# Spline coefficients stacked as high and low parts over 128 rows, and work around units 14 to 31 reordered

## The diff under test

The high part and the low part of the coefficients now lie in one tile of 128 rows: rows 0 to 63 hold the high parts of two row blocks of 32, rows 64 to 127 their low parts, and `phi` is repeated to match. One product then takes the place of two. A tile holds two row blocks where it held three, so twelve tiles take the place of eight: one for gate and up of each chunk, and one for down of each two chunks. ScalarE still rounds the tile (all 128 rows), VectorE now subtracts (rows 64 to 127, in place of GpSimd's 96 rows), and six tiles are rotated, two of them in the storage of `la`. Around this, the order of steps in units 17 to 31 and behind them is changed on all engines; the ring's order of banks is not.

```diff
+TILES = 3 * PAIRS // 2
+def tile_of(p, w):
+    return 3 * (p // 2) + (1 if w == 2 else 2 * (p % 2))
...
-        phi = sb("phi", [P, 3, P], F32R)
+        phi = sb("phi", [P, 2, P], F32R)
...
-        coef = sb("coef", [96, 2 * CHUNK])
-        coef_hi = [sb("coef_hi", [96, 2 * CHUNK], F32R), la[:, 0:2 * CHUNK]]
-        coef_lo = [sb("coef_lo", [96, 2 * CHUNK], F32R), la[:, 2 * CHUNK:4 * CHUNK]]
+        coef = sb("coef", [P, 2 * CHUNK])
+        own = [sb(f"stacked{n}", [P, 2 * CHUNK], F32R) for n in range(2)]
+        stacked = [own[0], la[:, 0:2 * CHUNK], own[1], own[0], la[:, 2 * CHUNK:4 * CHUNK], own[1]]
...
             def spline_weights(p, w):
-                pe.wait_ge(coef_ready, p + 1)
+                t = tile_of(p, w)
+                pe.wait_ge(coef_ready, t + 1)
                 bank = claim("spline", p, w)
-                pe.matmul(bank[:, :], phi[0:96, w, :], coef_hi[p % 2][:, :], start=True, stop=False)
-                pe.matmul(bank[:, :], phi[0:96, w, :], coef_lo[p % 2][:, :], start=False, stop=True
+                pe.matmul(bank[:, :], phi[:, p % 2 if w == 2 else w, :], stacked[t % 6][:, :], start=True, stop=True
                           ).then_inc(blk_full, 1)
...
# TensorE, behind the loop of units
+            spline_weights(7, 0)
             scores(29)
-            spline_weights(7, 0)
             turn_probs(28)
+            out_project(27)
+            probs_v(28)
             values(15, 0)
-            probs_v(28)
-            out_project(27)
...
             y_to_tokens(0)
             scores(31)
             turn_probs(30)
+            keep_busy(8, claim("gate", 0))
+            probs_v(30)
             out_project(29)
-            probs_v(30)
-            keep_busy(8, claim("gate", 0))
+            turn_probs(31)
             x2_to_features(0)
-            turn_probs(31)
...
+            keep_busy(8, claim("gate", 3))
+            down(0)
             gate_up(3)
-            down(0)
             gate_up(4)
+            gate_up(5)
             down(1)
+            gate_up(6)
             down(2)
-            gate_up(5)
-            keep_busy(14, wo_bank[0])
-            gate_up(6)
+            down(3)
             gate_up(7)
-            down(3)
+            y_to_tokens(1)
             down(4)
-            y_to_tokens(1)
+            down(5)
             keep_busy(12, claim("gate", IB))
-            down(5)
...
# ScalarE
+            def high_coef(t):
+                act.wait_ge(coef_made, t + 1)
+                if t in (1, 4):
                     wait_block(act, "lora", WO, PAIRS - 1)
+                elif t % 3 == 1:
+                    wait_block(act, "spline", 2 * (t // 3) - 3, 2)
+                elif t > 2:
+                    wait_block(act, "spline", 2 * (t // 3) - 2 + (t % 3 > 0), 1)
+                copy(stacked[t % 6][:, :], coef[:, :], ACT.Copy).then_inc(coef_hi_ready, 1)
...
             gate_tanh(1)
             norm_apply_act(2, 1)
+            gate_tanh(2)
             inner_high(0)
             inner_high(1)
-            gate_tanh(2)
+            exp_add_k(2)
+            exp_keep(2)
+            exp_add_k(3)
+            exp_old(2)
+            exp_keep(3)
+            inner_high(2)
+            exp_new(2)
             gate_tanh(3)
-            exp_new(2)
-            exp_add_k(2)
-            exp_add_k(3)
-            exp_keep(2)
-            inner_high(2)
-            exp_old(2)
...
# VectorE
+            def low_coef(t):
+                dve.wait_ge(coef_hi_ready, t + 1)
+                part = stacked[t % 6][64:128, :]
+                low(part, coef[64:128, :], part).then_inc(coef_ready, 1)
...
             first_stats(1)
+            set_exts(3)
+            inner(1)
             norm_apply(2, 1, 0)
-            inner(1)
             scan_top(2)
             make_gap(2)
-            set_exts(3)
             scan_top(3)
             make_gap(3)
             inner(2)
-            inner(3)
             scan_bb(2)
             scan_aa(2)
+            scan_aa(3)
+            scan_bb(3)
+            inner(3)
             inner(4)
-            scan_bb(3)
-            scan_aa(3)
             invert_den(2)
+            invert_den(3)
+            inner(5)
             make_y(2)
-            inner(5)
-            invert_den(3)
             make_y(3)
...
# GpSimd
-            def low_coef(p):
-                pool.wait_ge(coef_hi_ready, p + 1)
-                gp.tensor_tensor(coef_lo[p % 2][:, :], coef[:, :], coef_hi[p % 2][:, :].bitcast(F32), ALU.subtract
-                                 ).then_inc(coef_ready, 1)
...
             inner_low(0)
             inner_low(1)
-            make_new_v(2)
             make_add_v(2)
             make_add_v(3)
-            inner_low(2)
             old_den(2)
             old_num(2)
+            inner_low(2)
             add_den(2)
+            old_den(3)
+            make_new_v(2)
+            add_den(3)
+            make_new_v(3)
+            old_num(3)
             inner_low(3)
...
```

More of the change, by code:

```diff
@@ L318, in stash_o, with load_tile @@
                              .bitcast(F32)).then_inc(stashed_o[n % 2], 16)
[L320 to L323, removed]
+            def load_tile(t):
+                wait_for(sp, coef_made, t)
+                sp.dma_start(knot_rows[:, :], knots[t, :, :]).then_inc(got_knots, 16)
+                sp.dma_start(spline_tab[:, :], spline[t, :, :]).then_inc(got_tab, 16)
             def load_piece(p):
@@ L354, in _ @@
                     load_v(n + 2)
-            for p in range(PAIRS):
-                load_spline(p)
+            load_tile(0)
+            load_piece(0)
+            load_tile(1)
+            for p in range(1, PAIRS):
+                if p % 2:
+                    load_tile(tile_of(p, 0))
+                    if p + 1 < PAIRS:
+                        load_tile(tile_of(p + 1, 0))
+                else:
+                    load_tile(tile_of(p, 2))
                 load_piece(p)
@@ L634, in _ @@
             project(30, 1)
+            spline_weights(7, 0)
             scores(29)
-            spline_weights(7, 0)
             turn_probs(28)
+            out_project(27)
+            probs_v(28)
             values(15, 0)
-            probs_v(28)
-            out_project(27)
             spline_weights(7, 1)
             project(31, 0)
+            project(31, 1)
             scores(30)
-            project(31, 1)
+            turn_probs(29)
+            out_project(28)
+            probs_v(29)
             spline_weights(7, 2)
-            turn_probs(29)
-            probs_v(29)
-            out_project(28)
             values(15, 1)
@@ L689, in _ @@
             gate_up(12)
+            gate_up(13)
             down(9)
             down(10)
-            gate_up(13)
+            gate_up(14)
             down(11)
             down(12)
-            gate_up(14)
             gate_up(15)
@@ L886, in slot @@
                 halves(s, 0)
+                if s == 22:
+                    high_coef(6)
                 if s == 24:
-                    copy_k(1)
+                    exp_new(0)
                 if s >= PHASE and odd:
@@ L891, in slot @@
                 halves(s, 1)
-                if s == 25:
-                    exp_new(0)
+                if s == 27:
+                    exp_add_k(1)
                 if s < PHASE and odd:
@@ L897, in slot @@
                     copy_probs(s - 2)
+                if s == 24:
+                    copy_k(1)
+                if s == 25:
+                    exp_old(0)
+                if s == 27:
+                    exp_keep(1)
+                if s == 28:
+                    high_coef(10)
+                if s == 15:
+                    high_coef(0)
+                if s == 16:
+                    high_coef(1)
                 if s > 0:
                     exponentials(s - 1)
-                if s == 24:
-                    exp_old(0)
+                if s == 21:
+                    high_coef(5)
+                if s == 29:
+                    high_coef(11)
                 if s >= PHASE:
@@ L905, in slot @@
                     high_weights(WV if odd else WQ, n + 1)
-                if s == 21:
-                    copy_k(0)
+                if s == 17:
+                    high_coef(2)
+                if s == 22:
+                    exp_add_k(0)
+                    exp_keep(0)
+                if s == 24:
+                    high_coef(7)
+                if s == 25:
+                    high_coef(8)
                 if s == 26:
[L909 to L912, removed]
+                    high_coef(9)
                 if s > 1:
                     high_out(s - 2)
[L915 to L918, removed]
+                if s == 18:
+                    high_coef(3)
+                if s == 19:
+                    high_coef(4)
                 if s >= PHASE:
@@ L922, in slot @@
                     high_weights(WK, n + 1)
-                if s == 22:
-                    exp_add_k(0)
+                if s == 21:
+                    copy_k(0)
```

(182 more changed lines are left out.)

42 lines of the change are left out of this document (13 added, 29 removed).

## The program it belongs to

```python
def spline_reconstruct(control_points, out_size, in_size):
    n = out_size * in_size
    idx, f = _catmull_rom_grid(control_points.shape[0], n)
    p0, p1, p2, p3 = (control_points[idx[0]], control_points[idx[1]], control_points[idx[2]], control_points[idx[3]])
    f2 = f * f
    f3 = f2 * f
    w = 0.5 * (2.0 * p1 + (p2 - p0) * f + (2.0 * p0 - 5.0 * p1 + 4.0 * p2 - p3) * f2 + (3.0 * p1 - p0 - 3.0 * p2 + p3) * f3)
    return w.reshape(out_size, in_size)

# feed-forward block: hidden 256, inner 1024
gate_w = spline_reconstruct(gate_cp, INTER, HIDDEN)
up_w = spline_reconstruct(up_cp, INTER, HIDDEN)
down_w = spline_reconstruct(down_cp, HIDDEN, INTER)
inter = jax.nn.silu(hidden @ gate_w.T) * (hidden @ up_w.T)
out = inter @ down_w.T

# whole layer
x = _layernorm(x + attention(x, ...))
x = _layernorm(x + wkv(decay, first, x, ctx_2048))
x = _layernorm(x + feed_forward(x))
```

## Baseline

| | before |
|---|---|
| time, median of 3 runs | 402.23 us (401.58 to 403.91) |
| the profiled execution's own time | 403.97 us |
| its span | 402.2 us |
| TensorE busy (matmul) | 380.0 us, 94% |
| VectorE busy | 279.4 us, 69% |
| ScalarE busy | 257.8 us, 64% |
| GpSimd busy | 249.3 us, 62% |
| mean granted TensorE clock | 0.982 of full speed |
| chain that ended last | TensorE 81%, VectorE 5%, issue 4%, ScalarE 3%, GpSimd 3% |

### Its profile

One profiled execution on the slowest core, in us unless ns is written; L12 is line 12 of the kernel. 1 busy time (PEld: TensorE's weight loads), 2 busy tenths in 40 slices (PEclk: granted clock), 3 DMA queues, 4 the chain that ended last, 5 costly groups with the idle time before them and its releaser, 6 DMA issues.

```text
span 402.2 us, 7414 instructions
## 1 busy us (share of the span) xinstructions
PE 380.0 (94%) x2532; PEld 346.2 (86%) x2532; DVE 279.4 (69%) x499; ACT 257.8 (64%) x642; POOL 249.3 (62%) x223
## 2 busy tenths in 40 slices
PE   8787999999999999999999999999998999899992
PEld 8676999999999999999899998999988778798882
DVE  2658586767878666548857699876894689776335
ACT  5569677787777767667767879878655385123220
POOL 0577749577676758656647589867832279642421
PEclk9989899999999999999999999999999999899998
DMA  8956264646632200051643524362100000000101
GB/s 263 331 190 255 81 254 138 251 124 237 233 131 71 68 2 29 10 194 42 209 124 131 167 88 129 123 203 64 44 10 2 0 2 0 2 0 2 52 2 52
DMA packets 13861, 43.34 MB, mean 108 GB/s; under 512 B 1600, under 2 KB 5568, under 8 KB 12288
## 3 DMA queue, kind: packets, MB, share of 16 engines
q1 hardware_dynamic: 11264, 29.63, 21.8%
q0 software_dynamic: 1728, 12.58, 9.5%
q10 hardware_dynamic: 832, 0.66, 0.6%
HBM read 29.23 MB, written 13.63 MB: 107 GB/s over the span
## 4 chain that ended last, share of the span: by engine, by line
PE 81%; DVE 5%; issue 4%; ACT 3%; POOL 3%; DMA 2%; SPq 0%; POOLq 0%; DVEq 0%; ACTq 0%
PE ring L373 14%; PE ring L375 14%; PE ring L374 14%; PE to_bank L497 7%; PE s_bank L480 7%; PE wo_bank L373 4%; PE wo_bank L374 4%; PE wo_bank L375 4%; PE to_bank L489 3%; DMA early<-in_w_qkv_dram 2%; PE s_bank L477 2%; PE ring L421 2%; PE ring L469 1%; PE ring L468 1%; PE ring L408 1%
## 5 line engine op out<-in xcount | busy, mean ns | idle before, releaser
L1448 POOL TENSOR_TENSOR turned<-turned,cst 128x512 f32<-128x512 f32 x64 | 82.0, 1285 | 35.4 <-ACT turned L717 34.1
L1046 DVE TENSOR_TENSOR ring<-ring,cst 128x512 f32<-128x512 f32 x64 | 44.4, 694 | 33.8 <-ACT turned L717 33.6
L1459 POOL TENSOR_TENSOR unit_bufs<-unit_bufs,row_inv 128x512 f32<-128x512 f32 x32 | 35.4, 1108 | 39.5 <-DVE row_inv L1097 39.5
L373 PE MATMUL ring<-xt_hi,wset 128*128 128x512 f32 x128 | 52.7, 412 | 2.6 <-issue 1.7
L374 PE MATMUL ring<-xt_lo,wset 128*128 128x512 f32 x128 | 50.8, 397 | 0.0
L375 PE MATMUL ring<-xt_hi,wset 128*128 128x512 f32 x128 | 50.8, 397 | 0.0
L716 ACT ACTIVATE turned<-ring 64x512 f32<-64x512 f32 x64 | 38.0, 594 | 16.9 <-PE ring L375 16.4
L738 ACT ACTIVATE unit_bufs<-s_bank,neg_max 128x128 f32<-128x128 f32 x128 | 45.0, 370 | 0.7 <-DVE neg_max L1090 0.7
L1055 DVE TENSOR_TENSOR unit_bufs<-ring,turned 128x512 f32<-128x512 f32 x64 | 43.5, 682 | 0.4 <-POOL turned L1448 0.3
L1454 POOL TENSOR_TENSOR wset<-early,wset 128x512 fp32r<-128x512 f32 x31 | 41.0, 1331 | 3.6 <-ACT wset L730 2.2
L752 ACT ACTIVATE ot_hi<-to_bank 128x512 fp32r<-128x512 f32 x32 | 19.1, 598 | 34.1 <-PE to_bank L497 32.9
(11 more groups left out here) (215 smaller groups left out, 1059.6 us busy)
## 6 DMA issues: line engine op xcount, KB each, us to landing
stash<-wset SPq DMA_DIRECT2D x6, 1536.0 KB, 5.7
wset<-stash POOLq DMA_DIRECT2D x6, 1536.0 KB, 7.7
early<-in_w_qkv_dram SPq DMA_DIRECT2D x8, 512.0 KB, 4.0
stash<-wset SPq DMA_DIRECT2D x6, 512.0 KB, 2.9
wset<-stash POOLq DMA_DIRECT2D x6, 512.0 KB, 4.2
early<-in_w_qkv_dram SPq DMA_DIRECT2D x8, 256.0 KB, 3.5
early<-in_w_o_dram SPq DMA_DIRECT2D x8, 256.0 KB, 2.8
early<-in_lora_b_dram SPq DMA_DIRECT2D x9, 192.0 KB, 2.5
```

The lines of the kernel that those rows point to most:

```text
L373: pe.matmul(dst, lh, rh, start=first, stop=False, skip_group_check=True)
L1046: v.tensor_tensor(bank, bank, rope_cos[m].unsqueeze(1).to_broadcast([P, GB, T]), ALU.mult).then_inc(cos_done, 1)
L1448: gp.tensor_tensor(turned[m][:, :, :], turned[m][:, :, :], rope_sin[m].unsqueeze(1).to_broadcast([P, GB, T]), ALU.mult).then_inc(turned_re ...
```

## On the chip

The edit saved 1.2% of the run time.

| | before | after |
|---|---|---|
| time, median | 401.9 us (401.27 to 403.91, 4 runs) | 397.5 us (396.37 to 398.33, 4 runs) |
| ratio, 95% interval | | 0.988 (0.983 to 0.993) |
| profiled execution's own time; its span | 403.97; 402.2 us | 398.33; 396.5 us |
| TensorE busy | 380.0 us | 373.6 us |
| VectorE busy | 279.4 us | 285.9 us |

The kernel became 1.2% faster by the ratio, 4.4 us by the medians.

The account below looks back on a forecast made before the run. TensorE was taken to bound units 16 to 31, and the second group's scans to set the end behind them. Sum: 402.2 - 4.5 (products) + 0.5 (waits) - 1.4 (new order) = 396.8 us, between 393.6 and 400.6.

Parts of the forecast that it names:

- the chain's share: Units 16 to 31: second products (L469) hold 1.9% of 232 us, 4.4 us for some 22, 0.20 us each.
- The forecast's reason, that the last two or three lie where TensorE already waits: Of the 24 removed products, these meet small TensorE waits, so 4.5 us is counted in place of 4.8.
- Row depth: Products on TensorE: row depth of 128 for 96 should cost a product nothing.
- 0.5 us of new waits: Units 16 to 31: VectorE's slack, 4 us in 25, carries its added work; some added TensorE waits, 0.5 us, are likely.
- at most 0.68: VectorE gets twelve subtractions of at most 0.68 us each, 8.2 us over some 15 units.
- the new order 1.4 us: Second group's scans, behind the last unit: an exponential not needed at once comes later, saving its two instructions, 1.4 us.
- a clock of 0.91: From 330 to 350 us, in the second group's scans, TensorE is busy 17.58 of 20 us at this clock.
- the forecast -4.0: Stage of the units: 4.5 us saved by the removed products, against 0.5 us of added TensorE waits.
- The forecast's slower case, 408 us: Late subtractions delay TensorE in the units, 8.4 us, and the tail is 2 us worse; chance of slower 0.05.
- 8.4 us of waits for late subtractions: Slower case, units: single `coef` tile passes three engines twelve times; TensorE waits 0.7 us in 12 units for VectorE.

## Afterwards

### Why the prediction came out right in time, and wrong in two of its terms

The forecast was 396.8 us, between 393.6 and 400.6; measured were 397.5 us. That the total is so near is luck: the stage of the units gained 1.8 us more than forecast, and the part behind it came out 2.4 to 3.1 us worse, and the two nearly cancel.

**The main cause.** The change takes 24 products of 512 columns from TensorE in a stage where it is idle for 3.9 of 162.3 us. With one such product put back ahead of each stacked one and all else as changed, the kernel took 401.94 us in place of 397.5, which is the kernel before (402.0) within measurement. That is 4.4 us, as much as the whole gain of 4.4; what else the change saved and cost, below, is 1.3 us on one side and 1.0 to 1.7 us on the other.

**What a product is worth.** The forecast read it from the chain's share, 0.20 us each, 4.8 us for 24, and counted 4.5. The starts are 0.23 to 0.24 us apart, 5.6 us for 24; put back, they cost 4.5 us in the stage, because four of them fall into waits. The forecast's reason, that the last two or three lie where TensorE already waits, held for the last two; two more, halfway through the stage, it had not seen. Its price was 0.03 us too low and its deduction of 0.3 us was too small by 0.8, and so 4.5 came out exact. The record's length, 0.40 us, would have promised 9.6 us. The Trainium skill gives for the isolated gap of one product the columns over 2.4 GHz and 2.5 ns, about 216 ns at 512 columns, and for the sustained stream of a real kernel about 131 ns ("TensorE: Matmul & The Clock Gate", section "Back-to-back issue gap"). The trace is 0.02 us above the first and does not bear out the second.

**Row depth.** 128 rows for 96 were to cost a product nothing. They cost nothing: the median record is 480 ns for 477, the next step starts 0.32 us behind one product alone at 128 rows and 0.31 us at 96, and the weight load is 190 ns at both depths. That a weight load's time hangs on its columns and not on its rows is also what the Trainium skill has under "LDWEIGHTS (loading the stationary operand)" of the same page; the trace agrees, with 190 ns at 96 and at 128 rows.

**The work added elsewhere.** 0.5 us of new waits were expected. This step failed, to the good side: TensorE's idle time in the stage fell from 3.88 to 3.35 us, VectorE's twelve subtractions delayed the stacked products by 0.2 us although they took 0.93 us each in the mean and not at most 0.68, and of the 5.8 us that the stage became shorter 1.3 us are not the products. They come with the stacking's other parts or with the new order in the units; which of them was not tried apart. A wait of 1.4 us for the first norm is gone and one of 1.6 us for VectorE has come.

**Behind the last unit.** The forecast gave the new order 1.4 us, because the exponentials that the scans need first no longer wait for one that they don't. This is the step that was wrong in sign. The head start is there: the scans' last result is ready 26.1 us behind the transposes that start the second group's scans, in place of 27.4. But the order that serves the scans first leaves TensorE without work for 4.0 us, and it comes back at the lower of its two clock levels, 1.2 GHz: the next 12 products are 0.43 us apart, not 0.23, and TensorE sends the result on 2.7 us after it was ready, where the changed kernel with the old order, at full clock, takes 1.1 us. In the kernel before, the new order alone made it 1.7 us slower (ratio 1.0028, 1.0003 to 1.0054); in the changed kernel the old order took 396.5 us and the new one, with 16 idle products in that wait and the clock up, 396.5 us too. By these medians the clock accounts for the 1.0 us lost in the changed kernel, and with the clock up the new order gains next to nothing by the end (79.8 us from the transposes for 79.9). By the mean clocks the wait does not cost the clock in every execution: the changed kernel's run at a mean clock of 0.989 took 396.4 us, its two at 0.977 took 398.3. The forecast had seen a clock of 0.91 in this stretch and did not ask which wait caused it, nor what a longer wait would do. The Trainium skill tells in "HAM oscillation — how this bites in real kernels" (page "TensorE: Matmul & The Clock Gate") that waits between bursts of products, there for transfers, bring the clock back to half; this trace, with a wait for VectorE, agrees: 0.43 us per product behind it.

**The sum.** Stage of the units -5.8 us for the forecast -4.0; behind it 1.0 us (by the changed kernel) to 1.7 us (by the kernel before) for the forecast -1.4. That gives -4.1 to -4.8 us, and -4.4 was measured. The forecast's slower case, 408 us, had the part behind the last unit 2 us worse by its new order, which came true nearly in size; its other part, 8.4 us of waits for late subtractions, did not: they were 0.2 us.

### What to carry to other kernels

Price a matmul that is to go by the distance between starts in a stage without waits, and put it back alone to prove it; its record is nearly twice as long. Judge a new order behind the busy stage by the longest single wait that it leaves on TensorE, not by how early the awaited result is ready: here a wait of 4 us left the next 12 products at half clock in the traced executions, and a result ready 1.3 us earlier won nothing by the end. An order made for one engine is an order for all: with TensorE's part of it alone put back the kernel lost 3.7 us, while with all four engines' parts put back it gained 1.0.

### What the runs showed of the hardware that was not expected

The kernel before has two groups of times with nothing between them: of 21 executions, 14 took 401.1 to 402.4 us at a mean clock of 0.987 to 0.993, and 7 took 404.1 to 404.4 us at 0.982 or 0.983. Its trace, which is of the second group, has eight starts 0.43 us apart behind a wait of 1.82 us; the changed kernel with the old order has a wait of 1.83 us at the same place and its clock stayed at 1.00. So a wait of this length costs the clock in one trace and not in another. That the same happens between executions of one program, and makes the step of about 2 us between the two groups, is argued from the mean clocks: the first group has no trace. Behind the wait of 4.0 us the clock was down in all three traces that hold one, but all three are of executions at 0.977 or 0.978, and others of the same kernels reached 0.986 to 0.989.

A scan of 128x516 on VectorE took 1.22 us once and 1.92, 2.14 and 2.17 us at other times in the trace of the changed kernel, the longer ones while GpSimd was busy nearly throughout, whose own sums went from 1.2 to 2.0 and 2.1 us. That they slow each other is argued from the times alone; no run here tests it.
